# Row maxima of a graph attention from pairs of 64-row matmuls

### What does this kernel compute?

```python
xn = layernorm(x)                                  # [3327, 256] float32
keys, queries, values = (einsum('nj,hjk->hnk', xn, W) for W in (Wks, Wqs, Wvs))
atts = einsum('hqk,hmk->hqm', queries, keys) / 8
atts = softmax(atts - 1e16 * (1 - adj), axis=-1)   # adj with ones on the diagonal
x = x + einsum('hqm,hmk,hko->qo', atts, values, Wo)
x = x + ffn(layernorm(x))                          # top 2 of 8 experts, gelu
```

### What does the change do?

The row maxima come from the high parts alone, as a product over 64 rows instead of 128. The high parts of the keys lie in both halves of `K`, so that the first query tile is multiplied in rows 0 to 63 and the second in rows 64 to 127, one matmul right behind the other into the two ring buffers; the second tile's queries lie in a new buffer `QX`. `Q` holds the high and the low part of the queries in its halves, `K2` the low part of the keys, loaded in each step from a new `k_dram`. The number of matmuls stays as it was. The maxima alternate between the two query tiles, one pair with each of seven groups. The sign is changed by the matrix that transposes the maxima, in place of an instruction on VectorE. In other stages loops with a counter (`Fori`) are written out, and the first masks are made in another order.

```diff
-WITH_GROUP = {6: (2, range(0, 1)), 7: (2, range(1, 3)), 8: (2, range(3, 5)), 1: (1, range(5, 7)),
-              2: (1, range(7, 9)), 3: (1, range(9, 11)), 4: (1, range(11, 13)), 5: (1, range(13, 14))}
+WITH_GROUP = {6: (2, range(0, 2)), 7: (2, range(2, 4)), 8: (2, range(4, 6)), 1: (1, range(6, 8)),
+              2: (1, range(8, 10)), 3: (1, range(10, 12)), 4: (1, range(12, 14))}
+FIRST_MASKS = (0, 2, 1, 3)
...
 def by_twos(eng, body):
-    with eng.Fori(0, CHUNKS // 2) as two:
+    for two in range(CHUNKS // 2):
...
 # project, store_chunk
                         sp.dma_start(K[part * DK:(part + 1) * DK, heads, bass.ds(c * C, C)],
-                                     qk[DK:P, part, pairs, :].rearrange("d p (a n) -> d (p a) n", a=2)).then_inc(stored[half][2 + part], 16)
+                                     qk[DK:P, HI, pairs, :].rearrange("d p (a n) -> d (p a) n", a=2)).then_inc(stored[half][2 + part], 16)
+                    sp.dma_start(k_dram[heads, :, bass.ds(c * C, C)].rearrange("a d n -> d a n"),
+                                 qk[DK:P, LO, pairs, :].rearrange("d p (a n) -> d (p a) n", a=2)).then_inc(stored[half][4], 16)
...
 # attend
+        QX = sb("QX", [P, 2, P], F16)
...
-                                 q_dram[HI, pair, :, c, :]).then_inc(q_in, 16)
+                                 q_dram[half, pair, :, c, :]).then_inc(q_in, 16)
+
+            def load_qx(u, pair, c):
+                sp.dma_start(QX[DK:P, u, :], q_dram[HI, pair, :, c, u * C + P:(u + 1) * C]).then_inc(qx_in[u], 16)
 
             def load_q2(u, pair, c):
-                sp.dma_start(Q2[0:DK, u, :], q_dram[LO, pair, :, c, u * C:(u + 1) * C]).then_inc(q2_in[u], 16)
+                sp.dma_start(Q2[0:DK, u, :], q_dram[HI, pair, :, c, u * C:(u + 1) * C]).then_inc(q2_in[u], 16)
 
             def load_k2(u, pair):
-                sp.dma_start(K2[0:DK, u, :], K[0:DK, pair * 2 + u, :]).then_inc(k2_in[u], 16)
+                sp.dma_start(K2[0:DK, u, :], k_dram[pair * 2 + u]).then_inc(k2_in[u], 16)
...
             def block_max(n, parity, b):
-                tile, kb = divmod(b, MAXBLOCKS)
+                kb, tile = divmod(b, 2)
...
             def row_max(n):
                 v.wait_ge(ring_free, (n + 1) * 2 * MAXBLOCKS)
-                v.tensor_reduce(rowmax[:, :], blockmax[:, :, :], AX, ALU.max).then_inc(rowmax_done, 1)
-                v.wait_ge(rowmax_done, n + 1)
-                v.tensor_scalar(neg[:, :, DK:DK + 1], rowmax[:, :].unsqueeze(2), -1.0, None, ALU.mult).then_inc(neg_done, 1)
+                v.tensor_reduce(top[:, :, DK:DK + 1].rearrange("p t o -> p (t o)"), blockmax[:, :, :], AX, ALU.max).then_inc(top_done, 1)
...
-            def max_block(n, h, parity, b):
-
-                tile, kb = divmod(b, MAXBLOCKS)
-                cols = min(MAXCOLS, N - kb * MAXCOLS)
-                if b < 2:
-                    pe.wait_ge(row_done, n * 2 + b + 1)
+            def max_pair(n, h, parity, kb):
+
+                if kb == 0:
+                    pe.wait_ge(row_done, n * 2 + 2)
+                    pe.wait_ge(qx_in[n % 2], n // 2 * 16 + 16)
                 else:
-                    pe.wait_ge(ring_free, n * 2 * MAXBLOCKS + b - 1)
-                pe.matmul(ring[:, b % 2, 0:cols], Q[:, parity, h, tile * P:(tile + 1) * P],
-                          K[:, h, kb * MAXCOLS:kb * MAXCOLS + cols], start=True, stop=True).then_inc(ring_full, 1)
+                    pe.wait_ge(ring_free, n * 2 * MAXBLOCKS + 2 * kb)
+                at = slice(kb * MAXCOLS, min((kb + 1) * MAXCOLS, N))
+                cols = at.stop - at.start
+                pe.matmul(ring[:, 0, 0:cols], Q[0:DK, parity, h, 0:P], K[0:DK, h, at], start=True, stop=True).then_inc(ring_full, 1)
+                pe.matmul(ring[:, 1, 0:cols], QX[DK:P, n % 2, :], K[DK:P, h, at], start=True, stop=True).then_inc(ring_full, 1)
```

More of the change, by code:

```diff
@@ L102, in moments_of @@
             v.wait_ge(sem, 16)
-            with v.Fori(first, end) as c:
+            for c in range(first, end):
                 for u in range(2):
@@ L182, in over_ahead @@
         whole(c, c)
-    with eng.Fori(0, TURNS) as two:
+    for two in range(TURNS):
         for i in range(2):
@@ L188, in over_ahead, with project @@
         use(c, c % 2, [])
-def project(nc, x, adj, w_qk, w_v, eye, q_dram, K, K2, V, spare):
+def project(nc, x, adj, w_qk, w_v, eye, q_dram, k_dram, K, K2, V, spare):
     with ExitStack() as ctx:
@@ L230, in project @@
         v_done, v_hi, v_free = sem("v_done"), sem("v_hi"), sem("v_free")
-        stored = [[sem(f"{what}_stored{half}") for what in ("q_hi", "q_lo", "k_hi", "k_lo")] for half in range(2)]
+        stored = [[sem(f"{what}_stored{half}") for what in ("q_hi", "q_lo", "k_hi", "k_hi_again", "k_lo")] for half in range(2)]
         block = ctx.enter_context(nc.Block())
@@ L265, in _ @@
                 normal.turn(sp, c, c)
-            with sp.Fori(0, TURNS) as two:
+            for two in range(TURNS):
                 for i in range(2):
@@ L363, in _, with attend @@
             project_chunk(CHUNKS - 1, 0)
-def attend(nc, adj, adj_t, eye, q_dram, K, K2, V, spare, att_dram):
+def attend(nc, adj, adj_t, eye, q_dram, k_dram, K, K2, V, spare, att_dram):
     with ExitStack() as ctx:
@@ L391, in attend @@
         blockmax = sb("blockmax", [P, 2, MAXBLOCKS], F32)
-        rowmax = sb("rowmax", [P, 2], F32)
-        neg = sb("neg", [P, 2, P], F16)
-        ident = sb("ident16", [P, P], F16)
+        top = sb("top", [P, 2, P], F16)
+        minus = sb("minus16", [P, P], F16)
         identb = sb("identb", [P, P], BF16)
@@ L403, in attend @@
         eye_in, q_in, q2_in, k2_in = sem("eye_in"), sem("q_in"), [sem("q2_in0"), sem("q2_in1")], [sem("k2_in0"), sem("k2_in1")]
+        qx_in = [sem("qx_in0"), sem("qx_in1")]
         const_v, const_a, const_p = sem("const_v"), sem("const_a"), sem("const_p")
@@ L408, in attend @@
         ring_full, ring_free = sem("ring_full"), sem("ring_free")
-        rowmax_done, neg_done, row_done = sem("rowmax_done"), sem("neg_done"), sem("row_done")
+        top_done, row_done = sem("top_done"), sem("row_done")
         scores_done, probs_done, used = sem("scores_done"), sem("probs_done"), sem("used")
@@ L456, in load_q @@
                     sp.dma_start(Q[half * DK:(half + 1) * DK, parity].rearrange("d (a b) n -> d a (b n)", b=2)[:, pair, :],
-                                 q_dram[HI, pair, :, c, :]).then_inc(q_in, 16)
+                                 q_dram[half, pair, :, c, :]).then_inc(q_in, 16)
+            def load_qx(u, pair, c):
+                sp.dma_start(QX[DK:P, u, :], q_dram[HI, pair, :, c, u * C + P:(u + 1) * C]).then_inc(qx_in[u], 16)
             def load_q2(u, pair, c):
-                sp.dma_start(Q2[0:DK, u, :], q_dram[LO, pair, :, c, u * C:(u + 1) * C]).then_inc(q2_in[u], 16)
+                sp.dma_start(Q2[0:DK, u, :], q_dram[HI, pair, :, c, u * C:(u + 1) * C]).then_inc(q2_in[u], 16)
             def load_k2(u, pair):
-                sp.dma_start(K2[0:DK, u, :], K[0:DK, pair * 2 + u, :]).then_inc(k2_in[u], 16)
+                sp.dma_start(K2[0:DK, u, :], k_dram[pair * 2 + u]).then_inc(k2_in[u], 16)
             load_q(0, 0, 0)
+            for u in range(2):
+                load_qx(u, 0, 0)
             sp.wait_ge(const_v, 1)
@@ L470, in _ @@
                 load_q(0, 0, pair)
-            for i in range(H // 2):
-                sp.wait_ge(piece_done, 2 * (i + 1))
+            for i in FIRST_MASKS:
+                sp.wait_ge(piece_done, 2 * (FIRST_MASKS.index(i) + 1))
                 sp.dma_start(spare[:, 2 * i * PIECE:2 * (i + 1) * PIECE].rearrange("p (k n) -> p k n", k=2),
@@ L493, in pair_of_steps @@
                             load_q2(0, pair + 1, c)
+                        if nxt is not None:
+                            sp.wait_ge(scores_done, s * NG + 2)
+                            if nxt != parity:
+                                load_qx(u, 0, c + 1)
+                            else:
+                                load_qx(u, pair + 1, c)
                     if not last:
@@ L509, in _ @@
         def _(g):
-            g.memset(neg[:, :, :], 0.0).then_inc(const_p, 1)
+            g.memset(top[:, :, :], 0.0).then_inc(const_p, 1)
             g.memset(lift[:, :], -MASKED).then_inc(const_p, 1)
@@ L571, in raise_diagonal, with mend @@
                 v.tensor_tensor(m, m, diag[:, :], ALU.max).then_inc(diag_done, 1)
[L573 to L586, removed]
+            def mend(c, parity, b):
+                kb, tile = divmod(b, 2)
+                end = min((kb + 1) * MAXCOLS, N)
+                piece = (tile * N + end - 1) // PIECE
+                v.wait_ge(piece_done, c * 2 * H + 2 * piece + 1 if c else 2 * FIRST_MASKS.index(piece // 2) + 2)
+                if kb == (c * 2 + tile) * P // MAXCOLS:
+                    raise_diagonal(masks[parity][:, 0, bass.ds(tile * N + (c * 2 + tile) * P, P)])
+                    v.wait_ge(diag_done, c * 4 + 1 + tile)
+                if b == 2 * MAXBLOCKS - 1:
```

(55 more changed lines are left out.)

### Where does the old version spend its time?

How to read it: one execution, slowest core, us unless ns; L and a number is a source line. 1 busy time by engine, 2 the same in 40 slices (tenths; PEclk the granted TensorE clock), 3 DMA queues, 4 the chain that set the end, 5 groups by cost and what they waited for, 6 DMA issues and landing times. The chain is left out here.

```text
span 2377.6 us, 63082 instructions
## 1 busy us (share of the span) xinstructions
PE 2109.2 (89%) x23837; PEld 1718.9 (72%) x23838; DVE 1920.0 (81%) x4444; ACT 1769.1 (74%) x2572; POOL 725.4 (31%) x614
## 2 busy tenths in 40 slices
PE   3959999999999999999999999999999956517993
PEld 2636888888888888888888888888878844416882
DVE  4638999999999999999999999999999938573444
ACT  2447989898998989898998989898998843403441
POOL 3002223232322223232222323222232339105771
PEclk9978999999999999999999999999999979558997
DMA  5772233323333333332333233332332145405666
GB/s 138 177 211 64 77 97 82 99 80 86 97 84 91 83 90 85 96 91 75 99 82 98 79 87 97 84 91 79 95 83 53 29 165 182 121 0 112 152 147 212
DMA packets 190092, 240.82 MB, mean 101 GB/s; under 512 B 78752, under 2 KB 146080, under 8 KB 189600
## 3 DMA queue, kind: packets, MB, share of 16 engines
q1 hardware_dynamic: 177488, 207.87, 32.8%
q0 software_dynamic: 8832, 26.22, 3.7%
q10 hardware_dynamic: 3536, 3.41, 0.4%
HBM read 141.09 MB, written 29.49 MB: 72 GB/s over the span
## 5 line engine op out<-in xcount | busy, mean ns | idle before, releaser
L648 ACT ACTIVATE prob<-scores 128x768 f32<-128x768 f32 (+1 forms) x832 | 726.4, 873 | 41.3 <-PE scores L721 26.1
L719 PE MATMUL scores<-Q,K 128*128 128x256 f16 x2704 | 737.9, 273 | 0.2 <-ACT prob_hl L650 0.2
L720 PE MATMUL scores<-Q,K 128*128 128x256 f16 x2704 | 737.6, 273 | 0.0
L650 ACT ACTIVATE prob_hl<-scores 128x768 f16<-128x768 f32 (+1 forms) x832 | 730.0, 877 | 0.0
L562 DVE TENSOR_TENSOR prob_hl<-prob,prob_hl 128x768 f16<-128x768 f32 (+1 forms) x624 | 651.9, 1045 | 59.9 <-ACT prob_hl L650 59.9
L735 PE MATMUL outp<-V,prob_hl 128*128 128x129 f16 x5408 | 586.8, 222 | 3.8 <-DVE prob_hl L562 2.1
L737 PE MATMUL outp<-V,prob_hl 128*128 128x65 f16 x5408 | 563.9, 194 | 0.0
L549 DVE CUSTOM_DVE_ANT_0 ring<-ring,mask 128x512 f32<-128x512 f32 (+1 forms) x784 | 499.0, 672 | 64.2 <-PE ring L698 58.0
L735 PEld LDWEIGHTS outp<-V,prob_hl 128*128 128x128 f16 x5408 | 487.9, 97 | 39.2 <-POOL prob_hl L516 9.5
L698 PE MATMUL ring<-K,Q 128*128 128x512 f16 (+1 forms) x1456 | 476.9, 370 | 39.2 <-ACTq L665 24.5
L737 PEld LDWEIGHTS outp<-V,prob_hl 128*128 128x128 f16 x5408 | 483.2, 98 | 7.1
(11 more groups left out here) (181 smaller groups left out, 1960.0 us busy)
## 6 DMA issues: line engine op xcount, KB each, us to landing
K<-K SPq DMA_DIRECT2D x104, 416.0 KB, 4.0
stage<-in_adj SPq DMA_DIRECT2D x97, 416.0 KB, 3.3
stage<-in_adj_t SPq DMA_DIRECT2D x97, 416.0 KB, 4.3
stage<-in_we POOLq DMA_DIRECT2D x16, 512.0 KB, 5.1
q_dram<-qk SPq DMA_DIRECT2D x52, 128.0 KB, 2.4
K<-qk SPq DMA_DIRECT2D x52, 128.0 KB, 2.5
Q<-q_dram SPq DMA_DIRECT2D x104, 64.0 KB, 3.3
att_dram<-att SPq DMA_DIRECT2D x52, 128.0 KB, 2.2
```

Source lines behind the costliest of these rows:

```text
L648: a.activation(prob[:, g % 2, 0:cols], scores[:, g % 2, 0:cols], ACT.Exp)
L650: a.activation(prob_hl[:, g % 2, HI, 0:cols], scores[:, g % 2, 0:cols], ACT.Exp).then_inc(probs_done, 1)
L719: pe.matmul(o, K[:, h, t * P:(t + 1) * P], Q[:, parity, h, :], start=True, stop=False)
L720: pe.matmul(o, K2[:, u, t * P:(t + 1) * P], Q2[:, u, :], start=False, stop=False)
```

### How long did it take before?

| | |
|---|---|
| median of three runs | 2381.22 us (2379.37 to 2383.4) |
| profiled execution, its own time | 2379.3 us |
| its span in the trace | 2377.6 us |
| TensorE matmuls busy | 2109.2 us, 89% |
| VectorE busy | 1920.0 us, 81% |
| ScalarE busy | 1769.1 us, 74% |
| GpSimd busy | 725.4 us, 31% |
| granted TensorE clock, mean | 0.951 |

### Faster or slower?

The kernel now needs 2.4% more time.

The changed kernel takes 2440.2 us (median of four, 2437.14 to 2442.93) against 2382.31 us in the same session: a ratio of 1.0245, interval 1.0226 to 1.0263, slower by 58 us. The predicted 2305 us and its range missed it. The profiled execution took 2442.53 us, its span is 2440.9 us.

What follows compares the result with a forecast made beforehand. VectorE was to bound the attention steps: 15.2 us plus 0.6 us of waits, 15.8 us per step, saving 0.86 us over 104 steps, 89 us; partial overlap takes back some 13 us. Predicted 2305 us, range 2262 to 2368 us.

Steps and rivals of the forecast that it cites:

- Half of 2.86 us is saved: Attention steps: fully overlapping 64-row row-maximum products turn 2.86 us into 1.43 us, cutting TensorE's work to 14.3 us per step.
- some 13 us in all: Attention steps: overlap only partial at changes between 128 and 64 rows pulls the likeliest time up by this much.
- 15.7 us: TensorE's work per attention step before the change: a 16.66 us step less 0.94 us of waits for the ring.
- The rival: Attention steps: 14 row-mode changes empty the array, up to 0.17 us each; about 2406 us, slower; chance one in eight.
- The busiest engine becomes the bound, with 0.6 us of waits: Attention steps: VectorE's 15.2 us becomes the bound, ScalarE's 15.0 us close behind; with waits 15.8 us per step.
- The terms outside the steps: Projection's quarter more stores against written-out loops, which save some microseconds: taken as equal.

### Why was the prediction wrong?

**The main cause.** The changed kernel loses 58 us because the overlap of the 64-row products shortens TensorE's work by next to nothing (16.10 to 16.08 us per step), while each pair now needs both ring buffers free at one moment and TensorE waits longer for them: 0.91 us per step instead of 0.43 us, over 104 steps about 50 us. In the two profiled executions the spans differ by 63 us. The 13 us beyond the steps are the opening of the attention, until its first step is finished (9.4 us), and a later end of the projection (5.1 us), less 1.7 us behind the attention.

**"Half of 2.86 us is saved" failed first.** The forecast took a step's fourteen row-maximum matmuls, 2.86 us, as halved by overlap, and TensorE's work as falling by 1.43 us, with some 13 us in all put aside for changes between 64 and 128 rows. The overlap came in full: the two matmuls of a pair start 3 to 4 ns apart. But the changes cost 0.1 us into the pair and 0.1 us out of it. With the pairs kept in one half of the array, so that the changes stayed and the overlap went, TensorE's work rose from 16.00 to 17.44 us per step against pairs over 128 rows: 0.21 us for each of seven pairs, 1.44 us, the same as what overlap saves. So TensorE's own work is 16.10 us before and 16.08 us after. The forecast also started too low, at 15.7 us: it took 0.94 us of waits, listed at weight loads, off a step of 16.66 us. The distances between matmul starts show 0.43 us of wait in an ordinary step of 16.52 us, because weight loads run ahead and part of their waiting is hidden.

**The rival had the right term, at the wrong price and with the wrong ending.** It had each of the 14 changes empty the array for up to 0.17 us, left 0.2 us of waits, and came to 2406 us. Measured a change costs about 0.10 us, which alone only cancels the gain; the slower time came from the waits, 0.91 us. The Trainium skill, "TensorEngine Tiling (Array Packing)", Key Properties, says that changing the tiling mode drains TensorE; the traces agree that a change costs time, 0.21 us per pair. They do not show what the time goes into: a weight load of 0.10 us, which otherwise runs one matmul ahead, starts only with the first matmul behind a change.

**"The busiest engine becomes the bound, with 0.6 us of waits" failed too.** VectorE did not become the bound: it is busy 14.8 us in a step of 17.0 us, and TensorE, with 16.1 us of own work and its waits, still sets the pace. The waits were taken as what was left over between engines; in fact they set the change of the time. The forecast named the pair that needs both buffers free at once, and gave it no price of its own. In the kernel before, VectorE reduced one buffer while TensorE filled the other. Afterwards a pair is filled, then both buffers are reduced, then the next pair may start. The opening, where nothing else runs, shows it bare. VectorE's maxima there, before:

```profile
183.21 0.70 DVE L549 CUSTOM_DVE_ANT_0 ring<-ring,mask 128x512 f32<-128x512 f32 x1
183.86 0.70 DVE L549 CUSTOM_DVE_ANT_0 ring<-ring,mask 128x512 f32<-128x512 f32 x1
184.68 0.70 DVE L549 CUSTOM_DVE_ANT_0 ring<-ring,mask 128x512 f32<-128x512 f32 x1
```

and after:

```profile
187.12 0.70 DVE L563 CUSTOM_DVE_ANT_0 ring<-ring,mask 128x512 f32<-128x512 f32 x1 [0.81 <-PE ring L711]
187.74 0.73 DVE L563 CUSTOM_DVE_ANT_0 ring<-ring,mask 128x512 f32<-128x512 f32 x1
189.34 0.70 DVE L563 CUSTOM_DVE_ANT_0 ring<-ring,mask 128x512 f32<-128x512 f32 x1 [0.81 <-PE ring L711]
```

Two blocks start every 2.2 us (187.12 to 189.34), with 0.81 us in which VectorE waits for the next pair; before, two blocks took 1.5 us (183.21 to 184.68), because the next one was filled into the other buffer meanwhile. TensorE ran at the lower of its two clock levels in both stretches (granted clock 0.50, 1.2 GHz), and a 64-row pair took 0.60 us there instead of 0.39 us in the steps. So filling a pair, and with it the wait, is longer here than in the steps. With pairs over 128 rows, giving each matmul the wait for its own buffer alone took the kernel from 2435.5 to 2395.8 us, the wait from 0.93 to 0.57 us per step. That shows what the shared wait costs 128-row pairs.

**What does not mend it.** The same two waits in the 64-row pairs gained only 14 us (2426.5 us), and moving 0.96 us per step of VectorE's work to GpSimd gained 11 us (2429.7 us), so VectorE's load is not the main cause. Why separate waits help 128-row pairs more, the starts within a pair tell. With separate waits the second 512-column matmul starts in the mean 0.32 us after the first over 128 rows, of which 0.22 us is the first one's own time. Over 64 rows it starts 0.15 us after the first, and all of that is wait, since a pair that overlaps has both halves start at once. What the overlap would save goes into waiting for the second buffer, and the changes of row mode are still paid. No run gave the 64-row pairs more than two buffers.

**The terms outside the steps.** A quarter more stores and the written-out loops were taken as equal, though no row priced the loops. With the loops written as before, the stores alone delayed the projection's end by 16.0 us in one execution; with the loops written out it was 5.1 us here and 1.9 to 2.6 us in five variants with the same projection. So they seem nearly equal, and both larger than thought; the loops alone were not measured. The longer opening, 6.4 us from the first row-maximum matmul to the first finished step, was not in the sum; with waits for single buffers it was 1.5 us over 128 rows and 2.3 us over 64. The new order of the maxima among the groups leaves at most 0.08 us per ordinary step (16.60 against 16.52 us).

### What carries over to other kernels?

Before packing small matmuls into parts of the array, count how often the row mode changes: here a pair that saves 0.21 us by overlap pays 0.21 us for going in and out, so runs of packed matmuls must be longer than one pair to gain, by these prices; no run here tried longer ones. Where two buffers were enough because one was filled while the other was drained, a change that fills both at once turns them into one buffer, and the producer waits while the consumer empties both. Four buffers should avoid that, which no run here tried. And price a wait from the distances between starts on the engine that sets the pace, not from the waits listed at its weight loads, which run ahead.

### What did the runs show of the hardware?

- Two 64-row matmuls in different halves of the array, into two PSUM buffers, start 3 to 4 ns apart and stream at once, as the Trainium skill, "TensorE: Matmul & The Clock Gate", Part 3 on packing small matmuls, has it with about 4 ns.
- A change between 64-row and 128-row matmuls costs about 0.1 us each way at the full granted clock: 0.32 us instead of 0.22 us behind a 512-column matmul, 0.12 us instead of 0.03 us behind a 65-column one. Two 64-row matmuls in the same half follow each other without it, after 0.22 to 0.23 us.
- With 26 more stores the projection ended 16.0 us later in one execution, in which the mean granted clock there was 0.90 to 0.93 instead of 1.00.
